# Joining the edge rows of the last two tiles to their sums, and a new order of steps for tiles 9 to 15

**Trace summary.** One profiled execution on the slowest core, in us unless ns is written; L12 is line 12 of the kernel. 1 busy time (PEld: TensorE's weight loads), 2 busy tenths in 40 slices (PEclk: granted clock), 3 DMA queues, 4 the chain that ended last, 5 costly groups with the idle time before them and its releaser, 6 DMA issues.

```text
span 164.9 us, 2595 instructions
## 1 busy us (share of the span) xinstructions
PE 139.5 (85%) x850; PEld 63.0 (38%) x850; DVE 109.4 (66%) x337; ACT 72.9 (44%) x174; POOL 83.7 (51%) x89
## 2 busy tenths in 40 slices
PE   6978999699999999999999996799999099994100
PEld 2432334244444444444444442264444055451100
DVE  3487799784598585969687769990579826644500
ACT  0375677527865678267466444616020413210200
POOL 1677787777777777777777777820022020000020
PEclk9999999999999999999999999789999959999555
DMA  5999999999999999999999998103001030001100
GB/s 141 258 291 317 383 322 240 193 204 267 242 197 279 215 219 280 273 235 296 205 201 234 310 259 204 53 4 127 0 4 32 2 129 4 0 4 64 70 16 0
DMA packets 19177, 27.92 MB, mean 169 GB/s; under 512 B 4268, under 2 KB 8748, under 8 KB 19160
## 3 DMA queue, kind: packets, MB, share of 16 engines
q1 hardware_dynamic: 11304, 17.00, 40.5%
q10 hardware_dynamic: 5200, 10.49, 26.4%
q0 software_dynamic: 2656, 0.23, 1.9%
HBM read 23.45 MB, written 4.27 MB: 168 GB/s over the span
## 4 chain that ended last, share of the span: by engine, by line
PE 59%; DVE 18%; DMA 9%; ACT 4%; issue 3%; SPq 2%; ACTq 1%; POOLq 1%; DVEq 0%
PE ps L595 27%; PE ps L601 26%; DMA xs<-in_x_dram 9%; DVE area L1153 3%; PE cps L668 2%; DVE maskT L891 2%; DVE yy L920 2%; ACT xh L479 2%; ACT xl L484 1%; DVE stats L925 1%; DVE wT L1076 1%; SPq L299 1%; PE cps L630 1%; PE eb L649 1%; ACTq L299 1%
## 5 line engine op out<-in xcount | busy, mean ns | idle before, releaser
L399 POOL DMA_INDIRECT adjv<-in_adj_dram,key_i x79 | 79.4, 1005 | 27.5 <-issue 23.8
L595 PE MATMUL ps<-xh,maskT 128*128 128x512 f16 x256 | 76.5, 385 | 2.7 <-DVE maskT L891 1.9
L601 PE MATMUL ps<-xl,maskT 128*128 128x512 f16 x256 | 76.6, 385 | 1.2 <-ACT xl L484 0.7
L492 ACT ACTIVATE mask<-adjf 128x512 f16<-128x512 f32 x58 | 36.8, 646 | 13.9 <-DMA adjf<-in_adj_dram 13.8
L601 PEld LDWEIGHTS ps<-xl,maskT 128*128 128x128 bf16 x256 | 25.0, 99 | 33.2 <-ACT xl L484 2.0
L595 PEld LDWEIGHTS ps<-xh,maskT 128*128 128x128 f16 x256 | 23.4, 99 | 32.1 <-DVE maskT L891 4.7
L891 DVE STREAM_TRANSPOSE maskT<-mask 128x1024 f32<-128x1024 f32 x16 | 19.9, 1243 | 9.9 <-ACT mask L492 9.7
L505 ACT ACTIVATE yb<-yy,shift,rstd 128x512 f32<-128x512 f32 x16 | 13.0, 814 | 17.2 <-DVE shift L932 17.2
L499 ACT ACTIVATE std<-mv 128x1 f32<-128x1 f32 x16 | 3.2, 203 | 30.2 <-DVE mv L927 21.9
L920 DVE SCALAR_TENSOR_TENSOR yy<-xs,kx,ps 128x512 f32<-128x512 f32 x16 | 11.9, 744 | 4.1 <-PE ps L601 3.2
L725 PE MATMUL ps<-calm 128*128 128x512 f16 x48 | 13.4, 439 | 1.2 <-DVE calm L837 1.2
(11 more groups left out here) (160 smaller groups left out, 87.3 us busy)
## 6 DMA issues: line engine op xcount, KB each, us to landing
adjf<-in_adj_dram ACTq DMA_DIRECT2D x32, 256.0 KB, 9.7
adjf<-in_adj_dram SPq DMA_DIRECT2D x32, 256.0 KB, 11.3
out_dram<-yb SPq DMA_DIRECT2D x7, 512.0 KB, 7.7
xs<-in_x_dram ACTq DMA_DIRECT2D x3, 512.0 KB, 15.5
xs<-in_x_dram SPq DMA_DIRECT2D x3, 512.0 KB, 16.3
adjv<-in_adj_dram,key_i POOLq DMA_INDIRECT x79, 4.9
yy<-in_L_gnn_Wq_dram SPq DMA_DIRECT2D x4, 256.0 KB, 10.5
yy<-in_L_gnn_Wk_dram SPq DMA_DIRECT2D x4, 256.0 KB, 15.7
```

What stands on the lines that cost most here:

```text
L399: pool.indirect_dma_start(out=out_, out_offset=None, in_=table, in_offset=bass.IndirectOffsetOnAxis(ap=index, axis=0)).then_inc(S[done], 16)
L492: ins = a.activation(by_word(t, q), columns(t, q), ACT.Copy, accum_out=parts[:, t, q:q + 1])
L595: ins = mm(ps[t % PB][:, :], maskT[:, t % TB, c, :, b], xh[:, 2 * c + b, :], start=(c == 0 and b == 0), stop=False)
L601: ins = mm(ps[t % PB][:, :], maskB[:, t % TB, c, :, b], xl[:, 2 * c + b, :], start=False, stop=(c == C - 1 and b == 1))
```

**Starting point.**

| What | us |
|---|---|
| profiled execution, whole | 166.67 |
| its span | 164.9 |
| PE busy | 139.5 |
| DVE busy | 109.4 |
| sum of the last tile (`yy`, L920) | 150.08 to 150.83 |
| last normalise (ScalarE, L505) | 152.74 to 153.55 |
| issue of the last store (SyncE) ends | 153.91 |
| edge rows ready (L1146) | 155.82 |
| issue of the scatter to its landing | 2.2 |

**Computes.**

```python
q = (x[sub] @ Wq.T + bq).reshape(-1, 8, 64)
k = (x[obj] @ Wk.T + bk).reshape(-1, 8, 64)
att = ((q * k).sum(-1) / np.sqrt(64)).T
scores = jnp.zeros((8, n, n)).at[:, sub, obj].set(att)
scores = jnp.where((1.0 - adj).astype(bool)[None], -jnp.inf, scores)
scores = scores.at[:, di, di].set(1e-07)
factor = jax.nn.softmax(scores, axis=2).sum(axis=0) / 8
out = layernorm(x + factor @ x)        # eps 1e-5
```

**Change tried.** Rows of tiles 0 to 13 that have an edge are still computed whole and scattered. For tiles 14 and 15 (`TS` = 14 and on) the correction of a row is placed on the row's partition by a one-hot matmul (`place_rows`) and added to the tile's sum ahead of its statistics (`merge_rows`); the scatter waits for the stores of tiles 0 to 13 alone. The hooks of the edge work stand 7 to 13 chunks earlier, VectorE's steps are ordered to match, and some first loads are issued at another place. Only the core of the diff is shown; `mark_rows`, `row_shares`, `row_sums`, `end_rows` are cuts of functions that were there.

```diff
-    OUTS = (T // YB, T // YB + 1)
+    TS = T - OG
+    OUTS = ((TS // OG + 1) // 2, TS // OG // 2)
...
-        ps = [pb(f"ps{i}", [P, H]) for i in range(PB)]
+        banks = pb("banks", [P, A, H])
+        ps = [banks[:, i, :] for i in range(2)] + [pb(f"ps{i}", [P, H]) for i in range(2, PB)]
+        eb, cps = banks[:, 2, :], banks[:, 3, :]
...
+        def shares(i):
+            return banks[:, :, (2 + i) * P:(3 + i) * P]
...
             for t in range(T):
+                if t < 2 * A:
+                    load_weights(t // A, t % A)
                 if t + 5 < T:
                     load_half(sp, t + 5, 0)
-                if t < 2 * A:
-                    load_weights(t // A, t % A)
...
             low_x(1)
+            load_half(act_e, 3, 1)
             cast(1, (0, 1))
             high_x(2)
             high_x(3)
+            load_half(act_e, 4, 1)
...
-            cast(2, (0, 1))
-            load_half(act_e, 3, 1)
-            load_half(act_e, 4, 1)
             load_half(act_e, 5, 1)
...
-                if 0 < t and t + 3 < T:
-                    cast(t + 3, range(A))
...
+                for u in {0: (), T - 5: (T - 2, T - 1)}.get(t, (t + 3,) if t < T - 5 else ()):
+                    cast(u, range(A))
...
+            def place_rows():
+                pe.wait_ge(S["f_coef_done"], 1)
+                pe.wait_ge(S["f_join_done"], 1)
+                for i in range(2):
+                    mm(ea[:, P + 2 * i:P + 2 * i + 2], place[0:SL, i, :], fcoef[0:SL, :], start=True, stop=True)
+                for q in range(A):
+                    for i in range(2):
+                        last = mm(shares(i)[:, q, :], place[R * q:R * (q + 1), i, :], fq[R * q:R * (q + 1), 1, :],
+                                  start=True, stop=True)
+                    last.then_inc(S["f_placed"], 1)
...
-                (11, 7): [lambda: edge_slots(0, C1, "f_act1_done", "f_slot1_done")],
-                (12, 2): [first_edges],
-                (13, 2): [lambda: edge_slots(C1, EC + 1, "f_act2_done", "f_slot2_done")],
-                (13, 4): [second_edges],
-                (13, 6): [spread_edges],
-                (14, 3): [lambda: fold_parts(len(BATCH) - 1)],
-                (14, 5): [lambda: edge_heads(0)],
-                (14, 6): [lambda: edge_heads(1)],
-                (14, 7): [lambda: edge_sums(0, 4)],
-                (15, 0): [lambda: edge_sums(4, 8)],
-                (15, 1): [lambda: edge_sums(8, 12)],
-                (15, 2): [lambda: edge_sums(12, 14)],
-                (15, 4): [over_heads],
-                (15, 6): [edge_rows],
-                (15, 7): [lambda: edge_sums(14, 15)],
+                (10, 6): [lambda: edge_slots(0, C1, "f_act1_done", "f_slot1_done")],
+                (11, 2): [first_edges],
+                (12, 3): [lambda: edge_slots(C1, EC + 1, "f_act2_done", "f_slot2_done")],
+                (12, 4): [lambda: fold_parts(len(BATCH) - 2)],
+                (12, 5): [second_edges],
+                (12, 7): [spread_edges],
+                (13, 1): [lambda: fold_parts(len(BATCH) - 1)],
+                (13, 7): [lambda: edge_heads(0)],
+                (14, 0): [lambda: edge_heads(1)],
+                (14, 1): [lambda: edge_sums(0, 4)],
+                (14, 2): [lambda: edge_sums(4, 8)],
+                (14, 3): [lambda: edge_sums(8, 12)],
+                (14, 4): [lambda: edge_sums(12, T - 2)],
+                (14, 6): [over_heads],
+                (14, 7): [edge_rows],
+                (15, 2): [row_means],
+                (15, 3): [place_rows],
...
-            edge_sums(15, T)
-            row_means()
...
+            def merge_rows(i):
+                t = TS + i
+                dve.wait_ge(S["f_placed"], A)
+                fast(v.tensor_copy(mcoef[:, i, :], ea[:, P + 2 * i:P + 2 * i + 2]))
+                fast(v.tensor_scalar(mcoef[:, i, 0:1], mcoef[:, i, 0:1], 1.0, None, ALU.add))
+                v.tensor_scalar(at_last[:, i:i + 1], eps[:, t:t + 1], -1.0, EPS, ALU.mult, ALU.add)
+                fast(v.tensor_tensor(in_last[:, i:i + 1], kx[:, t:t + 1], mcoef[:, i, 0:1], ALU.mult))
+                v.scalar_tensor_tensor(out=eps[:, t:t + 1], in0=at_last[:, i:i + 1], scalar=mcoef[:, i, 1:2],
+                                       in1=eps[:, t:t + 1], op0=ALU.mult, op1=ALU.add)
+                fast(v.scalar_tensor_tensor(out=by_quarter(yy, t), in0=by_quarter(xs, t), scalar=in_last[:, i:i + 1],
+                                            in1=shares(i), op0=ALU.mult, op1=ALU.add))
+                dve.wait_ge(S["mm_done"], t + 1)
+                v.scalar_tensor_tensor(out=yy[:, t, :], in0=ps[t % PB][:, :], scalar=mcoef[:, i, 0:1],
+                                       in1=yy[:, t, :], op0=ALU.mult, op1=ALU.add).then_inc(S["y_done"], 1)
...
-            for t in range(T - 4):
+            for t in range(T - 6):
...
-                if t in (5, 6, 9, 10):
-                    turn_weights((5, 6, 9, 10).index(t))
-                if t == T - 6:
-                    find_active(0, C1, "adjv1_in", C1, "f_act1_done")
-                    make_hots(0, C1, "f_slot1_done", "f_hot1_done")
+                if t in (6, 7):
+                    turn_weights(t - 6)
+            find_active(0, C1, "adjv1_in", C1, "f_act1_done")
+            make_hots(0, C1, "f_slot1_done", "f_hot1_done")
+            row_scales((T - 6) // OG)
+            plain_sums(T - 6)
...
+            plain_sums(T - 3)
+            scores()
+            plain_stats(T - 3)
             count_chunks()
+            row_counts()
+            row_shares()
+            plain_scale(T - 3)
+            row_weights()
+            join_edges()
+            row_sums()
+            end_rows()
+            merge_rows(0)
             plain_stats(T - 2)
+            finish_rows()
             plain_scale(T - 2)
+            merge_rows(1)
             plain_stats(T - 1)
             plain_scale(T - 1)
```

More of the change, by code:

```diff
@@ L169, in gnn_attention_layernorm_kernel @@
         picked = area[:, 2048:2048 + P].rearrange("p (a b) -> p a b", a=SA)
-        own_row = area[:, 1536:1536 + T * SL].rearrange("p (t e) -> p t e", t=T)
+        own_row = area[:, 1536:1536 + TS * SL].rearrange("p (t e) -> p t e", t=TS)
         gT = area[:, 0:2 * HT * P].rearrange("p (w k e) -> p w k e", w=2, k=HT)
@@ L190, in gnn_attention_layernorm_kernel @@
         fsame = sb("fsame", [P, SL])
+        place = sb("place", [P, 2, P])
+        in_last = sb("in_last", [P, 2])
+        at_last = sb("at_last", [P, 2])
+        fcoef = sb("fcoef", [P, 2])
+        mcoef = sb("mcoef", [P, 2, 2])
         fuT = sb("fuT", [P, SL])
@@ L256, in gnn_attention_layernorm_kernel @@
         d1 = sb("d1", [P, T])
-        ps = [pb(f"ps{i}", [P, H]) for i in range(PB)]
+        banks = pb("banks", [P, A, H])
+        ps = [banks[:, i, :] for i in range(2)] + [pb(f"ps{i}", [P, H]) for i in range(2, PB)]
+        eb, cps = banks[:, 2, :], banks[:, 3, :]
         ea = pb("ea", [P, H])
-        eb = pb("eb", [P, H])
         fps = pb("fps", [P, H])
-        cps = pb("cps", [P, H])
         fy = cps[:, P:2 * P]
@@ L271, in gnn_attention_layernorm_kernel @@
             f_seg_done f_exp_done f_part_done f_total_done f_w_done f_edges_done f_pick_done f_y_done f_ms_done f_mean_done f_var_done
-            f_std_done f_row_done f_row_out nch_done
+            f_std_done f_row_done f_row_out f_join_done f_coef_done f_placed last_out nch_done
                         hots_done compact_done picked_done chosen_done idx_done sub_rows_in obj_rows_in kb_done keyT_done keyT_used skey_done
@@ L324, in load_x, with by_quarter @@
                 .then_inc(S[f"x_in{i}"], 16)
+        def shares(i):
+            return banks[:, :, (2 + i) * P:(3 + i) * P]
+        def by_quarter(tensor, t):
+            return tensor[:, t, :].rearrange("p (q n) -> p q n", q=A)
         block = ctx.enter_context(nc.Block())
@@ L332, in store_rows @@
                 sp.dma_start(out_tiles[:, lo:hi, :], yb[:, lo % YB:lo % YB + hi - lo, :])\
-                    .then_inc(S[f"out_done{lo // OG % 2}"], 16)
+                    .then_inc(S[f"out_done{lo // OG % 2}" if lo < TS else "last_out"], 16)
             sp.dma_start(pr[:, 0:EW, :], pairs[0:P * EW, :].rearrange("(p c) w -> p c w", p=P))\
@@ L379, in settled @@
                     sp.wait_ge(S[f"out_done{i}"], 16 * OUTS[i])
+                sp.wait_ge(S["last_out"], 32)
                 sp.wait_ge(S["f_row_out"], 16)
@@ L533, in _ @@
                     high_x(i + 1)
+                else:
+                    cast(2, (0, 1))
                 low_x(i)
@@ L544, in _ @@
             for t in range(T):
-                if 0 < t and t + 3 < T:
-                    cast(t + 3, range(A))
-                    if t + 6 < T:
-                        load_half(act_e, t + 6, 1)
-                if t == T - 2:
+                for u in {0: (), T - 5: (T - 2, T - 1)}.get(t, (t + 3,) if t < T - 5 else ()):
+                    cast(u, range(A))
+                if 0 < t and t + 6 < T:
```

(94 more changed lines are left out.)

**Outcome.** Faster: a run takes 2.7% less time than it did.

The changed kernel takes 161.28 us (160.78 to 161.65) against 166.53 us for the kernel before, run beside it: 5.25 us less. The measured ratio is 0.9731, with a 95% interval of 0.9678 to 0.9784. The profiled execution has a span of 159.7 us against 164.9.

The account below looks back on a forecast made before the run. From 33 us the matmuls were taken to set the pace, then a chain of sums, statistics, rows and scatter. 166.54 - 3.5 (shorter end) - 0.8 gave about 162.2 us, range 159.0 to 165.2.

Parts of the forecast that it names:

- the last sum's place: Behind the last matmul: last sum some 1.5 us after it, near its old 150.08 to 150.84 us; 0.8 us taken off.
- The scatter leaves the end: End of kernel: scatter done earlier, the last store lands near 156.3 us and ends it; about 3.5 us off.
- The gap at the first hook: TensorE near 94 us, waiting for the 68th gather: 3 to 5 us idle, about 2 us of clock, 1.5 us more than before.
- The second gap and its half clock: TensorE, 120 to 131.5 us before: gathered rows asked for earlier and used later, so gap and clock loss, 5.1 us, go.
- TensorE's added steps: Inside tile 15: two new placing steps and the row means cost TensorE some 1.5 us.
- The last matmul ends near 148 us: End of TensorE's work: last matmul near 148 us, against 150.0 in the kernel before.
- The slower outcome: First hook stalls, edge chain reaches place_rows 5 us late, tile 15 waits at half clock: about 168 us; chance of slower 0.08.

**Why the prediction was right, and which of its steps failed.**

The forecast was 162.2 us (159.0 to 165.2); 161.28 us were measured. The total held in part by luck, because two mis-sized terms lay on opposite sides: for the shorter end I took off 3.5 us, and it was 7.6; for the last sum's place I took off another 0.8 us, and it came 2.4 us later.

The main cause of the gain: the kernel before ended with GpSimd's drain, the last instruction of its program, which begins when the scatter of the edge rows has been handed over and lasts 8.1 us. With the last two tiles' edge rows joined to their sums, the scattered rows no longer need the last sum, the drain begins at 151.4 instead of 156.5 us, and the span ends at 159.7 instead of 164.9. With the new order kept and only the scattered rows made ready behind the last tile again, the drain began 4.2 us later, the span was 4.2 us longer, and the time was 165.41 us. With the scatter and GpSimd's waits ahead of it left out of the old kernel, it took 160.18 us with all its old gaps; with the scatter alone left out and the waits kept, 164.17 us, and GpSimd drained for 6.77 us to the end.

- *The scatter leaves the end; this takes off 3.5 us.* That the scatter sets the old end was right; by what it does so was not, and so the size was not: I ended both kernels at the landing of their last write (the scatter's 2.2 us behind the end of its issue at 157.78 us, the store's near 156.3). The 2.2 us count from the start of the issue at 156.76, so the scatter had landed at 159.0; SyncE had seen all writes landed by 159.3 us, 5.6 us ahead of the end, and what ended the kernel was GpSimd's drain. From the last sum to the end of the span it went from 14.1 to 6.5 us, 7.6 us less. This term was the one on which the gain hangs, and it was sized by the wrong instruction.
- *The gap at the first hook costs 3 to 5 us idle and about 2 us of clock.* (The hook is the place in TensorE's order where the first part of the edge work stands; it asks for 68 of the 79 gathers.) The cause, the 68th gather, was right, but it was 7.4 us and 2.75 us. TensorE was there at 92.5 us, not 94, and the gather took 7.7 us to land. The 3.3 to 7.8 us that I had for it came from the eleven gathers behind it, and of these the nearest, begun at 93.1 us, had taken the 7.8 us; the median of 4.9 says nothing of the 68th.
- *The second gap and its half clock, 5.1 us, go.* So it was: the wait for the gathered rows went from 3.7 to 0.3 us, and TensorE was granted full clock from 128 us on.
- *TensorE's added steps cost 1.5 us.* From the end of the matmul ahead of the placing steps to the start of the next it was 1.1 us, and the row means are 0.3 us of busy time: about right.
- *The last matmul ends near 148 us, the last sum at its old place.* They failed with the first gap: 150.94 us and 153.22 us, 1.0 and 2.4 us later than before. The last sum follows its matmul by 2.3 us instead of the 1.5 I allowed: VectorE runs without a pause from 146.68 us to the last sum, two merges, tile 14's statistics and the last steps of the scattered rows in one queue. Between 30 and 56 us TensorE gained 1.1 us, most likely by the loads moved forward, which I had not counted. The slower outcome that I named, tile 15 waiting for the placing steps, did not come: TensorE has no wait for them.

So the new order of the middle steps, taken alone, brought at most about 1 us in this form (165.41 against 166.47 us with the scattered rows made ready late): its closed gap was paid out again at the first hook. That this was not bound to be so is shown by the same kernel with 56 gathers asked for at first: 158.27 us, though TensorE then waits 5.5 us at the second hook, which asks for the rest of the gathers, since the last gathers land as late as ever.

**What to carry to other kernels.**

Look at what ends last on every engine's queue, not only at the last write: an engine that still has work late may have a long close of its own behind it, and bringing *its* last instruction forward is then worth more than any gap in the middle. Before asking for gathered data earlier, find when the last of them lands, by the landing times of the gathers issued at that time; asking ahead of that only moves the wait to a place where it also costs clock. And a total that comes out as forecast proves no term: read each one again in the trace after.

**What the runs showed of the hardware.**

GpSimd's drain at the end of its program took 6.77 us when its last work was gathers (begun at 133.9 us with the scatter and the waits left out, at 154.4 us with the scatter alone left out), and 8.10 us with the scatter issued just ahead, the same in four kernels within a few nanoseconds, while SyncE's took 13 ns, ScalarE's 8 ns and VectorE's 40 or 41 ns. Its drain at the opening of the program took 0.19 us. The Trainium skill, "VectorE: DVE Perf Modes", section "The DRAIN you can't avoid", tells of drains at a constant 12 ns or so on all engines, from what stands around the kernel. The drains here stand on the first and last line of the kernel itself; on SyncE and ScalarE they are near that figure (13 and 8 ns), on GpSimd at the end they are not, and there the measurement decides. What GpSimd does in that time no run here shows, nor how long its drain is at the end of a program without gathers.

VectorE came to its own drain 3.5 to 4.2 us behind its last operation (155.09 to 158.7 us in the changed kernel), though between them it only loads one value and passes over the branch for many edges. In the changed kernel that branch ends at 155.9 us, and the trace has no instruction of VectorE in the 2.8 us from there to the drain. No run took this apart; with GpSimd out of the way it is one of the two next limits, the landing of the last store being the other.
